# Warm-up products on a constant tile, and a different order of the first weight loads

## The edit

The tile for the warm-up products is a new one, `warm`, that VectorE fills with ones as its first instruction; there are 8 such products instead of 7, and the wait for the identity comes after them. SP's queue waits, after the loads of blocks 1 and 2 to 3 of the first layer, until block 1 has landed, and issues the rest then. Blocks 4 to 7 of the first layer are one load instead of two. The load of the small parameters moves from SP's queue to ScalarE's, behind the load of block 0.

```diff
--- before.py
+++ after.py
@@ -59,12 +59,13 @@
 LAST_BY_SP, LAST_BY_ACT = LAST[:-1], LAST[-1]
 
 H_RING, HID_RING, G_RING = 4, 4, 3
-WARM_UPS = 7
+WARM_UPS = 8
 LAG = 3
 
 
 W1_CHUNKS = [(0, 1), (1, 2), (2, 4), (4, 6), (6, 8)]
 W2_CHUNKS = [(0, 2), (2, 4), (4, 6), (6, 8)]
+LANDING1_OF = [0, 1, 2, 3, 3]
 CHUNK1_OF = [next(k for k, (a, z) in enumerate(W1_CHUNKS) if a <= j < z) for j in range(HC)]
 CHUNK2_OF = [next(k for k, (a, z) in enumerate(W2_CHUNKS) if a <= j < z) for j in range(HC)]
 
@@ -149,6 +150,7 @@
         rows_hi = sb("rows_hi", [P, IC, HALF], F32R)
         rows_lo = sb("rows_lo", [P, IC, HALF], F32R)
         ident = sb("ident", [P, P])
+        warm = sb("warm", [P, P])
         table_warm = sb("table_warm", [P, 1])
         ones = sb("ones", [B, P])
 
@@ -157,7 +159,7 @@
 
         x0_landed = [sem(f"x0_landed{c}") for c in range(DC)]
         x_landed = [None] + [sem(f"x_landed{g}") for g in range(1, GROUPS)]
-        sw1_landed = [sem(f"sw1_landed{k}") for k in range(len(W1_CHUNKS))]
+        sw1_landed = [sem(f"sw1_landed{k}") for k in range(4)]
         sw2_landed = [sem(f"sw2_landed{k}") for k in range(2)]
         w1_landed = sem("w1_landed")
         w2_landed = sem("w2_landed")
@@ -168,6 +170,7 @@
         pool_step = sem("pool_step")
         dve_step = sem("dve_step")
         ident_ready = sem("ident_ready")
+        warm_ready = sem("warm_ready")
         consts_ready = sem("consts_ready")
         x_hi_ready = [sem(f"x_hi_ready{g}") for g in range(GROUPS)]
         x_lo_ready = [sem(f"x_lo_ready{g}") for g in range(GROUPS)]
@@ -268,14 +271,11 @@
         def _(sp):
             for c in range(DC):
                 sp.dma_start(acc[:, 0, c], xt[:, 0, c]).then_inc(x0_landed[c], 16)
-            for k in (1, 2):
-                a, z = W1_CHUNKS[k]
-                sp.dma_start(w1_raw[:, a:z], w1s[:, a:z]).then_inc(sw1_landed[k], 16)
-            sp.dma_start(sm[:], small).then_inc(small_landed, 16)
+            sp.dma_start(w1_raw[:, 1:2], w1s[:, 1:2]).then_inc(sw1_landed[1], 16)
+            sp.dma_start(w1_raw[:, 2:4], w1s[:, 2:4]).then_inc(sw1_landed[2], 16)
+            sp.wait_ge(sw1_landed[1], 16)
             sp.dma_start(w2_raw[:, 0:2], w2s[:, 0:2]).then_inc(sw2_landed[0], 16)
-            for k in (3, 4):
-                a, z = W1_CHUNKS[k]
-                sp.dma_start(w1_raw[:, a:z], w1s[:, a:z]).then_inc(sw1_landed[k], 16)
+            sp.dma_start(w1_raw[:, 4:8], w1s[:, 4:8]).then_inc(sw1_landed[3], 16)
             sp.dma_start(w2_raw[:, 2:8], w2s[:, 2:8]).then_inc(sw2_landed[1], 16)
             for g in range(1, GROUPS):
                 sp.dma_start(acc[:, g], xt[:, g]).then_inc(x_landed[g], 16)
@@ -409,6 +409,7 @@
         @block.scalar
         def _(act):
             act.dma_start(w1_raw[:, 0:1], w1s[:, 0:1]).then_inc(sw1_landed[0], 16)
+            act.dma_start(sm[:], small).then_inc(small_landed, 16)
             act.wait_ge(ident_ready, 1)
             nc.scalar.activation(table_warm[:], ident[:, 0:1], ACT.Gelu_apprx_tanh)
 
@@ -422,7 +423,7 @@
 
             def high_w1(k):
                 a, z = W1_CHUNKS[k]
-                act.wait_ge(sw1_landed[k], 16)
+                act.wait_ge(sw1_landed[LANDING1_OF[k]], 16)
                 nc.scalar.activation(w1_hi[:, 0, a:z], w1_raw[:, a:z], ACT.Copy).then_inc(sw1_hi_ready[k], 1)
 
             def high_w2(k):
@@ -659,7 +660,7 @@
 
             def high_w1(k):
                 a, z = W1_CHUNKS[k]
-                dve.wait_ge(sw1_landed[k], 16)
+                dve.wait_ge(sw1_landed[LANDING1_OF[k]], 16)
                 v.tensor_copy(w1_hi[:, 0, a:z], w1_raw[:, a:z]).then_inc(sw1_hi_ready[k], 1)
 
             def low_weights(n, j):
@@ -681,6 +682,7 @@
                                                   in1=of_block(h_hi[:, n % H_RING], i0, i1), op0=ALU.mult, op1=ALU.subtract)
                 last.then_inc(h_ready, 1)
 
+            v.memset(warm[:], 1.0).then_inc(warm_ready, 1)
             v.memset(run_sum[:], 0.0).then_inc(dve_step, 1)
             chain[0] += 1
             high_w1(0)
@@ -744,7 +746,7 @@
         def _(pe):
             def warm_up(count):
                 for _ in range(count):
-                    nc.tensor.matmul(hid[0][:, 0:P], ident[:], ident[:], start=True, stop=True)
+                    nc.tensor.matmul(hid[0][:, 0:P], warm[:], warm[:], start=True, stop=True)
 
             def product(to, s_hi, s_lo, m_hi, m_lo, first, final):
                 nc.tensor.matmul(to, s_hi, m_hi, start=first, stop=False)
@@ -844,8 +846,9 @@
                      (11, 1): [(turn_last, 0)], (11, 5): [(turn, 2)]}
             EXPERT_LOADS = [(3, j) for j in (2, 3, 4, 5)]
 
+            pe.wait_ge(warm_ready, 1)
+            warm_up(WARM_UPS)
             pe.wait_ge(ident_ready, 1)
-            warm_up(WARM_UPS)
 
 
 
```

## The program it belongs to

```python
# layer 0, added to x
gate_scores = softmax(((aggregates of x) @ gate_w + gate_b) * (1 + scale) + shift)
w_be = normalised weights of the top 2 of 4 experts            # for each batch element
for e in range(E):
    h = gelu(x @ ew1[e] + eb1[e]); y = h @ ew2[e] + eb2[e]
    out = out + w_be[:, e] * mask[e] * y                       # mask: a third of the tokens off for experts 1, 2
x = x + out + gelu(x @ sw1 + sb1) @ sw2 + sb2
# layer 1
w = weight * cond / sqrt(256);  w = w * rsqrt(sum(w * w) + 1e-8)
x = x + (einsum('boi,bil->bol', w, x.reshape(2, 256, 1024))).reshape(2, 1024, 256)
```

## Where the time went without the edit

| | before |
|---|---|
| device time, median of 3 | 276.9 us (276.51 to 277.23) |
| device time of the profiled execution | 277.21 us |
| span of its profile | 275.4 us |
| TensorE busy (PE) | 270.1 us, 98% of the span |
| VectorE busy (DVE) | 180.4 us, 66% |
| ScalarE busy (ACT) | 118.6 us, 43% |
| GpSimd busy (POOL) | 21.8 us, 8% |
| DMA packets and bytes | 5503, 15.97 MB |

### Its profile

The page is one execution under the profiler, slowest core; times in us unless marked ns, Lnnn a source line. Parts: engine busy times, 40 slices in busy tenths (PEclk is TensorE's granted clock), DMA queues, the critical chain, the costliest instruction groups (busy, mean ns, idle before and its releaser), DMA issues.

```text
span 275.4 us, 3870 instructions
## 1 busy us (share of the span) xinstructions
PE 270.1 (98%) x1324; PEld 230.6 (84%) x1324; DVE 180.4 (66%) x381; ACT 118.6 (43%) x221; POOL 21.8 (8%) x63
## 2 busy tenths in 40 slices
PE   7899999999999999999999999999999999999995
PEld 7688888788788888888888888889999888888895
DVE  3695879463698389857468656459888655337374
ACT  3754242222555555353534422256625232475831
POOL 2400000258700000000100000000000000000000
PEclk9999999999999999999999999999999999999999
DMA  6940000004413402240000340000020020000022
GB/s 177 381 171 2 0 1 0 2 0 136 172 14 140 155 0 56 102 155 0 2 2 14 142 155 2 4 2 2 2 79 2 0 79 2 2 0 4 4 76 76
DMA packets 5503, 15.97 MB, mean 58 GB/s; under 512 B 1248, under 2 KB 2016, under 8 KB 4448
## 3 DMA queue, kind: packets, MB, share of 16 engines
q1 hardware_dynamic: 5184, 15.26, 15.6%
q10 hardware_dynamic: 288, 0.26, 0.3%
HBM read 13.42 MB, written 2.10 MB: 56 GB/s over the span
## 4 chain that ended last, share of the span: by engine, by line
PE 95%; DMA 2%; DVE 1%; SPq 0%; ACT 0%; issue 0%; DVEq 0%
PE mlp L750 16%; PE hid L750 16%; PE mlp L752 16%; PE mlp L751 16%; PE hid L751 15%; PE hid L752 15%; DMA w_raw<-in_w1s_dram 2%; PE mlp L786 1%; SPq L270 0%; DVE w_lo L645 0%; ACT w_hi L426 0%; DVE acc L739 0%; PE mlp L797 0%; DVE rows_lo L735 0%; PE hid L797 0%
## 5 line engine op out<-in xcount | busy, mean ns | idle before, releaser
L506 ACT ACTIVATE gelu<-hid,b 128x512 f32<-128x512 f32 x64 | 44.0, 689 | 90.1 <-PE hid L752 90.1
L714 DVE CAST h_hi<-gelu 128x512 fp32r<-128x512 f32 x88 | 37.5, 426 | 64.2 <-ACT gelu L506 63.8
L750 PE MATMUL hid<-x_hi,w_hi 128*128 128x512 f32 (+1 forms) x190 | 72.5, 382 | 0.8 <-DVE w_lo L645 0.8
L751 PE MATMUL hid<-x_lo,w_hi 128*128 128x512 f32 (+1 forms) x190 | 71.9, 378 | 0.0
L752 PE MATMUL hid<-x_hi,w_lo 128*128 128x512 f32 (+1 forms) x190 | 71.8, 378 | 0.0
L752 PE MATMUL mlp<-h_hi,w_lo 128*128 128x512 f32 (+1 forms) x176 | 66.3, 377 | 0.0
L750 PE MATMUL mlp<-h_hi,w_hi 128*128 128x512 f32 (+1 forms) x176 | 66.3, 377 | 0.0
L751 PE MATMUL mlp<-h_lo,w_hi 128*128 128x512 f32 (+1 forms) x176 | 66.3, 377 | 0.0
L716 DVE TENSOR_TENSOR h_lo<-gelu,h_hi 128x512 fp32r<-128x512 f32 x88 | 61.6, 700 | 3.0
L750 PEld LDWEIGHTS hid<-x_hi,w_hi 128*128 128x128 f32 x190 | 35.7, 188 | 7.5 <-DVE w_lo L645 1.2
L752 PEld LDWEIGHTS hid<-x_hi,w_lo 128*128 128x128 f32 x190 | 35.7, 188 | 6.2
(11 more groups left out here) (141 smaller groups left out, 203.8 us busy)
## 6 DMA issues: line engine op xcount, KB each, us to landing
w_raw<-in_w1e_dram SPq DMA_DIRECT2D x4, 1024.0 KB, 4.8
w_raw<-in_w2e_dram SPq DMA_DIRECT2D x4, 1024.0 KB, 4.9
acc<-in_xt_dram SPq DMA_DIRECT2D x3, 512.0 KB, 8.4
out_dram<-acc SPq DMA_DIRECT2D x6, 256.0 KB, 2.1
w_raw<-in_w1s_dram SPq DMA_DIRECT2D x3, 256.0 KB, 6.3
w_raw<-in_w2s_dram SPq DMA_DIRECT2D x1, 768.0 KB, 7.9
acc<-in_xt_dram SPq DMA_DIRECT2D x2, 256.0 KB, 3.3
out_dram<-acc SPq DMA_DIRECT2D x3, 128.0 KB, 2.0
```

The lines of the kernel that those rows point to most:

```text
L506: nc.scalar.activation(gelu[:, n % G_RING], hid_bank(n)[:], ACT.Gelu_apprx_tanh, bias=by).then_inc(gelu_ready, 1)
L714: v.tensor_copy(h_hi[:, n % H_RING], gelu[:, n % G_RING]).then_inc(h_hi_ready, 1)
L750: nc.tensor.matmul(to, s_hi, m_hi, start=first, stop=False)
L751: nc.tensor.matmul(to, s_hi, m_lo, start=False, stop=False)
```

## Forecast, written ahead of the run

TensorE, busy 98% of the span, was taken as the bound, so time could be won only where it waits or runs slowly. The terms 0.8 + 0.1 - 0.2 = 0.7 us gave 276.2 us, range 275.7 to 276.9.

## Timing with the edit

The edit hardly moved the run time (+0.35%).

| | before | after |
|---|---|---|
| device time, median of 19 runs each | 276.82 us (276.46 to 278.34) | 277.74 us (277.33 to 280.89) |
| ratio | | 1.0035, 95% interval 1.0019 to 1.0052 |
| device time of the profiled execution | 277.21 us | 277.74 us |
| span of its profile | 275.4 us | 275.9 us |

The kernel became slower by about 0.9 us. The two profiles differ by 0.5 us; the other 0.4 us is that the profiled execution of before lies 0.39 us above its median, while that of after lies on it.

The account below looks back on a forecast made before the run.

Parts of the forecast that it names:

- the term for the held load: Blocks 4 and 5's load, now 512 KB, issued at about 5.5, lands at 9.0 to 9.5, giving back 0.2 us.
- the new wait: TensorE, 0.8 us earlier, waits at block 4 for the low part made from the late load: 0.2 us.
- The gain at the start: TensorE's wait of 0.79 us at 9.51, for the third block's low weight part, can go whole.
- The prize: Net gain at TensorE: 0.8 + 0.1 - 0.2 = 0.7 us, staying to the end.
- The hold itself: Later loads kept back until block 1's weights land, about 5.0; the load of blocks 2 and 3 lands by about 6.9.
- The rival that was named: Held loads keep about 6 us, land near 11.8; TensorE waits some 1.7 us more; 278.6 us; slower given 0.08.
- The warm-ups: Sixteen instructions of 0.24 us from about 1.0 end near 4.8, against 4.87; 0.1 us for the earlier start.

## Looking back

### Why the prediction was wrong

It said 276.2 us, 0.7 less than before; the change took 277.74 us, 0.9 us more.

- **Main cause, and the step that failed.** The step is the term for the held load. Blocks 4 to 7 of the first layer, merged to one load of 512 KB and issued only after block 1's weights had landed, were to land at 9.0 to 9.5 and to give back only 0.2 us of the gain. They landed at 10.37 and took back all of it and more. The hold, SP's wait for block 1, ended at 5.31 instead of 5.0, so the load was issued at 5.70; and from issue to landing it took 4.67 us, where 3.5 to 4.0 had been assumed. The low part of block 4 is made about 3.6 us behind that landing, before (about 9.85 to 13.46) and after (10.37 to 13.94), so block 4 began at 13.99 instead of 13.70 although TensorE had been 1.27 us ahead. With the merge undone and the hold kept, the load of blocks 4 and 5 landed at 9.55, block 4 began at 13.17, and the kernel took 276.9 us, a ratio of 1.0008 to the kernel before, against 1.0035 for the whole change. So about 0.75 us of the loss comes from the merge: blocks 4 and 5 were made to wait for blocks 6 and 7.

- **Why it came so late is argued, not shown.** The prediction had itself named what makes a load slow, other loads queued behind it, but priced that for blocks 2 and 3 alone. Right behind the held load, at 6.18, SP issued 768 KB and then more. Between 5.70 and 10.37 the DMA moved 248 GB/s, some 1.16 MB, while the held load and the 256 KB issued just ahead of it are 0.79 MB. So by estimate about a third of the traffic belonged to loads issued behind it. No run kept those back.

- **How a late load became a wait of TensorE.** The prediction looked for the new wait at block 4, which reads those weights. A longer one came before that: ScalarE works in order, and behind its wait for blocks 4 to 7 stood the second layer's first weights, which had landed at about 8.6, and the second gelu. TensorE waited 1.18 us for those weights. The two waits don't add up: block 4's low part is made behind the same work, so without the first wait TensorE would have stood until 13.94 all the same. With ScalarE's order changed and every load left as it was, the merged load still landed at about 10.2, but block 4's low part was ready 1.4 us behind it instead of 3.57, TensorE had neither wait, and the kernel took 276.0 us (ratio 0.9977, 0.9966 to 0.9988). This shows the mechanism: the late landing cost what it did through the work placed between it and the low part.

- **The gain at the start was real, and was lost within 4 us.** As forecast, the wait for the third block's weights went, and block 2 began at 8.24 instead of 9.51. The second layer's first product began at 12.32, against 12.34 before: all of the 1.27 us had gone into the new wait. After a wait the first product takes 0.33 us of TensorE's time, against 0.23 in a row, so one product into block 4 TensorE was 0.39 us behind the kernel before (14.32 against 13.93), most of the 0.5 us between the two spans.

- **The prize was about right, for another kernel, and partly by luck.** The 0.7 us that was forecast is close to what the kernel with ScalarE's other order won (276.0, where the kernel before took 276.66), but the terms differ: TensorE was 1.27 us ahead at block 2, not 0.9. The 0.79 us read from the profile of before was that of an execution at 277.21 us, and it was taken off a median of 276.9. With the old order of loads and the new warm-ups alone, an execution of 276.35 us had the same load land at about 6.4 instead of 8.08, and no wait at all. So part of the prize was probably not there in a usual execution.

- **The hold itself was judged rightly.** Without it the kernel took 278.34 us (ratio 1.0060): the load of blocks 2 and 3 took 6.58 us and TensorE waited 1.64 us for it. In the five profiles with the hold, ScalarE began to convert blocks 2 and 3 at 6.06 to 6.27; in the three without it, at 6.42, 8.10 and 8.72. The rival that was named, that the held loads keep their 6 us, did not come about either: the merged one took 4.67 us. The price of the hold was an almost empty DMA, 20 to 29 GB/s from 5.6 to 6.5 us, where the kernel before moved 137 to 139. Yet from 2.50 to 8.08 it moved as much as before (229 against 223 GB/s), so the gap alone does not explain the late load. The Trainium skill, "DMA: Bandwidth & Descriptors", section "Anatomy of one DMA — SWDGE (gpsimd) path", written for transfers that GpSimd issues, says that DMA engines don't wait on semaphores, a wait being done by the issuing sequencer ahead of dispatch. The trace agrees for SP's loads, in that SP issues nothing from 2.55 to 5.33 and the queues run dry.

- **The small parameters** were not in the sum. With their load back on SP's queue the hold ended 0.26 us earlier and the kernel took 277.39 us (ratio 1.0028, 1.0017 to 1.0039, which overlaps that of the whole change). With that load left on ScalarE's queue the hold ended anywhere from 5.15 to 5.37 in four profiles, against 5.07 here, so a delay by the small parameters is not shown. The Trainium skill, on the same page, section "Issuing engines are not separate DMA queues", says that transfers run on the same 16 DMA engines and interleave, whichever engine issues them. No run here shows the effect of that clear of the spread.

- **The warm-ups**, given 0.1 us, are worth nothing measurable: alone they gave a ratio of 0.9995 (0.9986 to 1.0003), and in a kernel without waits the old ones gave 0.9975 where the new ones gave 0.9977.

What stays open: why the DMA, busy nearly all the time from 8 us on, moved 324 GB/s from 9.50 to 10.50 in the kernel after and 442 in the kernel before; and why one load lands up to 1.7 us apart in two executions with the same order of loads. ScalarE's other order was not tried in the kernel before, so how much of the 276.0 us is due to the hold and how much to the order is not separated.

### What to carry to other kernels

When a load is moved or merged, look for every instruction that stands behind its wait on an engine that works in order, not only for those that read its data: here the longest wait was for other weights, which had landed 1.7 us earlier. Where the load can't be made earlier, shorten the work between its landing and its use: 1.4 us instead of 3.57 made the same late load harmless. A merged load makes its first half arrive with its second; 0.75 us was lost so. Before a wait in the profile is booked as the prize, compare the profiled execution's own time with the median.

### What was not expected of the hardware

The spacing of TensorE's 128x512 products at the start is about 0.43 us and then falls to 0.23 us, which would fit a step from the lower to the upper of its two clock levels (1.2 and 2.4 GHz). TensorE had been busy, but for short waits, since 1.0 or 1.5 us in each of these runs, yet the change came before 5.1 us in the profile of the kernel after, at about 5.6 with the other order and the old warm-ups, and only at about 6.5 with the new warm-ups alone. It does not follow the warm-ups' start. The granted clock in the profile's stretches from 1.5 to 14.5 us is 1.00 throughout before and after, so no row shows the clock itself stepping. It set little: block 2 began at 8.24 to 8.39 in these three runs.
